# Second and third attention of an eight-layer kernel: sums of exponentials first, interleaved projections, layernorm entry by halves

**Profiler page.** One profiled execution on the slowest core, in us unless ns is written; L12 is line 12 of the kernel. 1 busy time (PEld: TensorE's weight loads), 2 busy tenths in 40 slices (PEclk: granted clock), 3 DMA queues, 4 the chain that ended last, 5 costly groups with the idle time before them and its releaser, 6 DMA issues.

```text
span 663.1 us, 7544 instructions
## 1 busy us (share of the span) xinstructions
PE 496.4 (75%) x2654; PEld 306.3 (46%) x2664; DVE 309.8 (47%) x784; ACT 180.1 (27%) x367; POOL 148.8 (22%) x167
## 2 busy tenths in 40 slices
PE   5997974898378876865688886857999578743884
PEld 2676652575144543443355543424333246631663
DVE  4895765034415544576122232556344379650221
ACT  2552451342122210200233343312121144301431
POOL 5000001775200000000466521000000023305542
PEclk9997597799658775787999998768999899955998
DMA  7600200344200000102377530002010400022110
GB/s 239 215 1 6 61 1 9 87 149 168 70 1 0 1 1 0 37 1 79 113 228 229 129 96 0 1 1 101 13 36 24 168 1 0 1 64 72 47 31 4
DMA packets 30103, 41.22 MB, mean 62 GB/s; under 512 B 7220, under 2 KB 23997, under 8 KB 29938
## 3 DMA queue, kind: packets, MB, share of 16 engines
q1 hardware_dynamic: 24482, 33.17, 15.2%
q0 software_dynamic: 5296, 7.17, 5.2%
q10 hardware_dynamic: 288, 0.39, 0.2%
HBM read 33.80 MB, written 7.63 MB: 62 GB/s over the span
## 4 chain that ended last, share of the span: by engine, by line
PE 43%; DVE 26%; issue 14%; DMA 5%; ACT 5%; POOL 5%; POOLq 0%; SPq 0%; DVEq 0%; ACTq 0%
PE bank L1029 3%; DMA xgr<-rows,idx 3%; PE bank L1037 3%; PE bank L779 3%; PE bank L1075 2%; DVE ind L2069 2%; PE bank L1079 2%; PE bank L885 2%; DVE PT L1823 2%; POOL rstd L446 2%; PE bank L1071 2%; PE bank L817 2%; PE bank L941 2%; PE bank L872 2%; DVE lg L1745 2%
## 5 line engine op out<-in xcount | busy, mean ns | idle before, releaser
L446 POOL TENSOR_TENSOR rstd<-ve,neghalf 128x8 f32<-128x8 f32 x8 | 13.2, 1654 | 283.6 <-DVE ve L1639 283.6
L959 PE MATMUL bank<-zero_bf 128*128 128x512 bf16 x95 | 32.6, 502 | 33.3 <-issue 12.7
L1301 ACT ACTIVATE PT<-bank 128x512 f32<-128x512 f32 (+1 forms) x52 | 28.4, 579 | 32.0 <-PE bank L1241 20.6
L2156 DVE SCALAR_TENSOR_TENSOR PT<-bank,xgr,sg 128x512 f32<-128x512 f32 x16 | 12.0, 751 | 48.6 <-ACT sg L1536 48.6
L959 PEld LDWEIGHTS bank<-zero_bf 128*128 128x128 bf16 x104 | 11.6, 121 | 48.4 <-issue 23.3
L684 PE MATMUL bank<-A,xaT 128*128 128x512 f32 x64 | 32.2, 628 | 2.4 <-ACT xaT L1301 2.4
L2185 DVE TENSOR_TENSOR PT<-bank,sg 128x352 f32<-128x352 f32 x15 | 7.9, 524 | 45.5 <-ACT sg L1570 45.5
L491 POOL DMA_INDIRECT xgr<-rows,idx x16 | 15.7, 982 | 56.3 <-DVE idx L1999 51.7
L469 POOL DMA_INDIRECT A<-rows,from_row x15 | 14.4, 962 | 49.4 <-DVE from_row L1985 45.1
L1029 PE MATMUL bank<-pr,wbig 128*128 128x320 f32 x64 | 24.7, 473 | 0.7 <-ACT pr L1301 0.7
L2112 DVE TENSOR_TENSOR PT<-bank,sg 128x512 f32<-128x512 f32 x16 | 11.1, 692 | 29.7 <-ACT sg L1487 29.7
(11 more groups left out here) (395 smaller groups left out, 1155.6 us busy)
## 6 DMA issues: line engine op xcount, KB each, us to landing
wbig<-in_fw SPq DMA_DIRECT2D x16, 768.0 KB, 4.5
wbig<-in_fw SPq DMA_DIRECT2D x8, 544.0 KB, 5.3
wbig<-in_fw SPq DMA_DIRECT2D x8, 512.0 KB, 3.7
wbig<-in_aw SPq DMA_DIRECT2D x1, 2048.0 KB, 9.4
rows<-xn SPq DMA_DIRECT2D x3, 512.0 KB, 3.7
wbig<-in_fw SPq DMA_DIRECT2D x8, 192.0 KB, 2.3
choices<-rowpad SPq DMA_DIRECT2D x1, 1024.0 KB, 14.5
lg<-choices SPq DMA_DIRECT2D x4, 256.0 KB, 3.6
```

Of the source, the lines that this page charges most:

```text
L446: pool.tensor_tensor(out=rstd[:, :], in0=ve[:, :], in1=neghalf[:, :], op=ALU.pow).then_inc(S("ln_rstd"), 1)
L959: pe.matmul(bank[free][:, :], zero_bf[:, 0:P], zero_bf[:, :], start=True, stop=True)
L1301: return act.activation(dst, src, ACT.Copy)
```

**Starting point.**

- runs: 677.31 us median of 3 (671.31 to 681.23)
- profiled execution: 664.8 us, of which 663.1 us from the first to the last instruction
- mean granted TensorE clock in it: 0.844
- busy share of that span: PE 75%, DVE 47%, ACT 27%, POOL 22%
- second attention, first add to last statistics: 171.97 to about 260.4 us
- third attention, keys to last statistics: 383.2 to about 448.4 us

**Reference program.**

```
x = x + attn0(layernorm(x), ctx)     x = x + ffn0(layernorm(x))   top 2 of 8 experts, capacity
x = x + attn1(ctx, ctx, layernorm(x)) x = x + ffn1(layernorm(x))  16 experts choose their tokens
x = x + attn2(layernorm(x), ctx)     x = x + ffn2(layernorm(x))   top 2 of 16 experts, all computed
x = x + attn3(layernorm(x), ctx)     x = x + ffn3(layernorm(x))   top 1 of 8 experts
```

**Patch.**

- **Sums first.** In both attentions the products with ones become a step `sums` of their own, ahead of `values`, and raise the semaphore `o2_mm` on their own; the reciprocal waits for the sums alone, the multiplication for the values. In the third attention the sums move to bank 7.
- **Interleaving.** In the second attention `row_scores` is split: features(b+2) goes ahead of project(b), then row_scores k = 0, sums(b+1), row_scores k = 1, values(b+1). In the third attention `query` is split into `turn` and `queries`; ACT takes the exponentials of batch 0 ahead of the second copy of queries and loads its exp table ahead of the loop by a one-column activation. DVE's statistics of a batch are taken one batch later, ahead of norm_x.
- **Halves.** At both entries the first half's add, statistics, variance and rsqrt run before the second half's; the second half's statistics follow norm_x of batches 0 and 1. There are two rsqrt instructions of four tiles in place of one of eight.
- **Fillers.** 16 products of zeros at the second attention's entry, started by the first half's transfer, and 2, 4, 3, 5 and 2 between the steps of batch 0; at the third's 8, and groups of half width (256 columns): 4, 4, 10 and 6.
- **Copies.** The eight copies of `keys3` move from DVE to ACT, four copies of the third attention's values (`values2`) from ACT to DVE.

```diff
             def attention1():
-                pe.wait_ge(S("y_in1"), 32)
-                keep_busy(11, 7)
+                pe.wait_ge(S("y_in0"), 32)
+                keep_busy(16, 7)
...
+                def sums(b):
+                    if b >= 1:
+                        pe.wait_ge(S("res2"), 2 * b)
+                    for c in range(2):
+                        for i in range(4):
+                            if c == 0:
+                                pe.wait_ge(S("exp2"), 4 * b + i + 1)
+                            mm = pe.matmul(bank[7][32 * i:32 * i + 32, c * 256:(c + 1) * 256], ones1[:, :, :].rearrange("p s n -> p (s n)"),
+                                           pe2[b % 2][:, i, c * 256:(c + 1) * 256], start=True, stop=True, skip_group_check=True)
+                    mm.then_inc(S("o2_mm"), 1)
...
                 query(0)
+                keep_busy(2, 6)
                 features(0)
-                row_scores(0)
+                keep_busy(4, 6)
+                row_scores(0, 0)
+                keep_busy(3, 6)
+                row_scores(0, 1)
+                keep_busy(5, 6)
                 turn_max(0)
+                keep_busy(2, 6)
                 for b in range(-1, B):
...
                     if b + 1 < B:
                         scores(b + 1)
+                    if b + 2 < B:
+                        features(b + 2)
                     if b >= 0:
                         project(b)
                     if b + 2 < B:
-                        features(b + 2)
-                        row_scores(b + 2)
+                        row_scores(b + 2, 0)
+                    if b + 1 < B:
+                        sums(b + 1)
+                    if b + 2 < B:
+                        row_scores(b + 2, 1)
                     if b + 1 < B:
                         values(b + 1)
...
                 def norm_out(b):
-                    dve.wait_ge(S("o2_mm"), b + 1)
+                    dve.wait_ge(S("o2_mm"), 2 * b + 1)
                     dve.reciprocal(rd1, bank[7][:, :].rearrange("p (c q) -> p c q", c=2)).then_inc(S("rd2"), 1)
                     dve.wait_ge(S("rd2"), b + 1)
+                    dve.wait_ge(S("o2_mm"), 2 * b + 2)
...
             def attention2():
-                query(0)
+                keep_busy(8, 6)
+                turn(0)
+                keep_half(4)
+                queries(0)
+                keep_half(4)
+                turn(1)
                 scores(0)
-                query(1)
+                queries(1)
                 pe.wait_ge(S("v2"), 4)
+                keep_half(10)
                 for b in range(B):
                     if b + 1 < B:
                         scores(b + 1)
+                    if b + 2 < B:
+                        turn(b + 2)
+                    if b == 0:
+                        keep_half(6)
+                    sums(b)
                     values(b)
                     if b + 2 < B:
-                        query(b + 2)
+                        queries(b + 2)
                     project(b)
...
+            def half_variances(h):
+                tiles = slice(4 * h, 4 * h + 4)
+                dve.tensor_scalar(ve[:, tiles], mv[:, tiles, 1], EPS, None, ALU.add).then_inc(S("ln_var"), 1)
...
-                    if layer == 2:
-                        keys3()
...
-                    variances(2 * layer)
+                    if layer in (1, 2):
+                        if layer == 2:
+                            values2()
+                        add_half = add_choices if layer == 1 else add_outputs1
+                        add_half(0)
+                        half_stats(0)
+                        half_variances(0)
+                        add_half(1)
```

More of the change, by code:

```diff
@@ L809, in values @@
                         pe.wait_ge(S("ob2"), b)
[L810 to L816, removed]
[L817 to L818 removed]
+                    for c in range(2):
+                        for i in range(4):
+                            mm = pe.matmul(bank[6][32 * i:32 * i + 32, c * 256:(c + 1) * 256], vb1[:, b, 4 * c + i].rearrange("p s n -> p (s n)"),
+                                           pe2[b % 2][:, i, c * 256:(c + 1) * 256], start=True, stop=True, skip_group_check=True)
                     mm.then_inc(S("o2_mm"), 1)
@@ L959, in keep_busy, with keep_half @@
                     pe.matmul(bank[free][:, :], zero_bf[:, 0:P], zero_bf[:, :], start=True, stop=True)
+            def keep_half(n):
+                for _ in range(n):
+                    pe.matmul(bank[6][:, 0:256], zero_bf[:, 0:P], zero_bf[:, 0:256], start=True, stop=True)
             def open_sums():
@@ L1372, in keys3, with proj_out, keys_out @@
             def keys3():
-                for q in range(4):
+                def proj_out(c):
+                    act.wait_ge(S("proj"), 12 + c + 1)
+                    if c >= 4:
+                        act.wait_ge(S("kmm"), 24 + 2 * ((c - 4) // 2) + 2)
+                    copy(kT3[:, c % 4, :], bank[3 + c % 2][:, 0:BK]).then_inc(S("projT"), 1)
+                def keys_out(q):
                     act.wait_ge(S("kmm"), 24 + 2 * q + 2)
@@ L1471, in attention2 @@
                         act.activation(pe2[b % 2][:, i, :], bank[i][:, :], ACT.Exp, scale=SCALE[2]).then_inc(S("exp2"), 1)
-                    if b + 2 < B:
-                        query(b + 2)
+                act.activation(table_try[:, :], neghalf[:, 0:1], ACT.Exp)
+                turned(0)
+                queries(0)
+                turned(1)
+                exps(0)
+                queries(1)
+                for b in range(B):
+                    if b + 2 < B:
+                        turned(b + 2)
+                    if b + 1 < B:
+                        exps(b + 1)
+                    if b + 2 < B:
+                        queries(b + 2)
             def normed(layer):
@@ L1844, in attention1 @@
                     residual(b)
[L1845 to L1847 removed]
+                batch_stats(B - 1)
             def attention2():
```

157 lines of the change are left out of this document (89 added, 68 removed).

**Effect.** New time over old: 0.954, so faster.

Four runs of the changed kernel gave 637.03 us as median (635.89 to 642.88), four of the kernel before on the same chip 674.31 (667.29 to 681.23); the ratio is 0.954, 95% interval 0.943 to 0.965 (ratios here leave disturbed runs out, so they are not quite those of the medians). Faster, as forecast, and by 12 us more than the 649 us written down; the range of 634 to 665 holds it.

The account below looks back on a forecast made before the run. PE (43% of the chain) and DVE (26%) were taken to bound the kernel, PE slow rather than idle. Terms 7.8 + 6.1 + 1.8 + 6.5 + 5.6 = 27.8 us off 664.8 gave 637.0, carried over to 649 us; range 634 to 665.

Parts of the forecast that it names:

- second entry, first transpose: Second attention's entry: halves bring the first transpose sooner, limited by 16 fillers; 0.6 to 2.0 us, taken as 1.5.
- second entry, from there to the first reciprocal: Second attention, 180 to 196.5 us: fillers raise PE's clock from 0.50 to full; gain 6.3 us.
- two full turns: Second attention's loop: reordering cuts each turn from 17.53 to 14.5 us; gain 6.1, ends 8.9 and -6.1.
- last turn: Second attention's last turn: half of the sums and values, 3.68 us, goes behind the reciprocal; gain 1.8 us.
- third entry: Third attention's entry: earlier transpose and exponentials, hidden table load, sums first, less fillers; 5.6 to 7.4 us, taken as 6.5.
- third loop and tail: Third attention's three intervals: 27.48 us falls to 21.9, at 7.3 each; gain 5.6, ends 8.9 and -5.5.
- the lower ends of my bounds: Loops at full clock: the chain of waits alone gives 13.1 us per second-attention turn, 6.2 per third-attention interval.
- full clock throughout: Rival, chance 0.15: both loops at full clock, turns of 13.1 and 6.2 us; gain 34.5, 642 us.
- Power and adds: Rival, chance 0.08: at the entries POOL's power and DVE's adds exclude each other, costing at most 0.7 us; 650 us.
- Slower: Rival, chance 0.05: clock 0.50 from the entry on, half-clock fillers become the bound; -9.6 us, 687 us.
- clock as before: Rival, chance 0.24: 0.50 at the second entry, loops at 0.71 and 0.66; gain 13.5 us, 663.5 us.

Follow-up runs that it names:

- e5: Kernel before with only the second attention's new fillers (16 from the first half's transfer, 2, 4, 5, 2 between steps); 660.96 us.
- e8: Changed kernel with DVE's norm_x between the two maxima, statistics behind the multiplication, and in the third attention statistics ahead of the reciprocal; 630.59 us.
- e2: Changed kernel with PE's old order in the second attention's loop (project, features, both row scores, sums, values); 648.8 us.
- e10: The changed kernel again, unaltered, for comparison; median of four runs 641.59 us, ratio to the kernel before 0.966.
- e9: Changed kernel with the second attention's fillers as before: 11, begun at the second half's transfer, none between the steps of batch 0; 645.4 us.
- e1: Changed kernel without the fillers between the steps of batch 0 in both attentions; the 16 and 8 ahead of the first transposes stay; 641.62 us.
- e3: Changed kernel with the sums behind the values in both attentions, the reciprocal waiting for both; 648.42 us.
- e6: Changed kernel with the eight copies of the keys back on DVE; 639.53 us.
- e7: Changed kernel without the early exp table load ahead of the third attention's loop; 641.42 us.
- e4: Changed kernel with the layernorm of both entries over all eight tiles at once, as before, and one rsqrt; 647.49 us.

**Why the prediction came out as it did.**

The forecast's terms against the two traces, us gained:

| term | forecast | measured |
|---|---|---|
| second entry, first transpose | 1.5 | 3.03 |
| second entry, from there to the first reciprocal | 6.3 | 5.78 |
| two full turns | 6.1 | 10.07 |
| last turn | 1.8 | 1.94 |
| third entry | 6.5 | 8.15 |
| third loop and tail | 5.6 | 8.84 - 0.38 |
| sum | 27.8 | 37.4 |

**The step that was mis-sized is the loops' clock.** I carried the 0.71 of the earlier trace rows over to the new turn and took 14.5 us, and for the third attention 7.3, midway to the clock of 0.66. Both ran at 1.00, and there the lower ends of my bounds were right: 13.1 and 6.2 worked out, 12.76 and 12.24, 5.90 to 6.43 measured. These two terms are 7.2 of the 9.6 us by which the sum fell short (4.0 and 3.2). The rival "full clock throughout" (642 us) described the loops, and I had set it lower for a bad reason: that the clock was 0.71 "with PE as busy". A mean between two levels says how long PE was at each, not that the work asks for it; e5 runs the same steps at 1.00.

**The chain itself was right.** Reciprocal 3.28, multiplication 0.70, then 5.83 us from projection to the second row scores (5.87 by my rows), maxima, statistics and norm_x: 12.76. That statistics ahead of norm_x count in full is what e8 takes back; the second turn is 0.5 shorter because no norm_x is left. e5 against after shows what is not clock in the first two turns: 13.83 to 12.76 and 13.82 to 12.24. That it is less than e2's 1.9 fits the statistics, about 1 us, which the change put on the path and which lay elsewhere before; no run has that move alone.

**Second entry.** Halves gave 3.0 instead of 1.5 us, since the clock rose within the 16 zeros and they took 5.17 and not 7.2. How soon it rises is not the kernel's doing alone: in e10, the same kernel, the gain is 2.3. That the longer fillers bring the rise is well supported: in all twelve traces with 16 zeros the clock rose within them, 2.8 to 5.9 us after the first add, and in the two with 11 (before and e9) it was at 0.50 until the first transpose. e9 loses 5.1 us at the first reciprocal; the fillers between steps alone are worth 2.9 (e1).

**Last turn: right size, wrong cause.** I gave 1.8 us to the values that go behind the reciprocal. e3 has neither that nor sums first and gains 2.90, with the last turn at 1.00 throughout (0.75 before). So most of it is the clock. In after the clock falls before the sums, which then take 1.07 us more than in e3, the whole of the 0.96 by which its turn is longer. With the clock up, sums first loses nothing: from multiplication to reciprocal this turn takes 4.71 us in e8, 4.93 in e3. Whether the sums' wait on the residual, which I had named and priced at nothing, lets the clock fall is open.

**Third attention.** The entry's parts: copies off DVE 1.6 at the first reciprocal (e6), the table 0.64 (e7, I had 1.28), sums first 0.9 (e3), the half-width fillers -0.7 (e1). Halves gave nothing there (e4), because the eight fillers that follow the keys end later than either norm_x. The remainder, of the 8.15, is not taken apart by a run; it holds the exponentials' new place and the clock. In the loop sums first earns 0.25 us in the one interval where e3 ran at 1.00; the rest of e3's loss came with a lower clock and is not shown to be the order's.

**Power and adds.** The timeline of the second entry has them together, as the earlier trace rows could not:

```profile
188.56 1.41 DVE L2239 TENSOR_TENSOR x<-lg,x 128x512 f32<-128x512 f32 x2
188.80 1.35 POOL L454 TENSOR_TENSOR rstd<-ve,neghalf 128x4 f32<-128x4 f32 x1 [7.40 <-DVE ve L1714]
...
192.92 1.01 POOL L454 TENSOR_TENSOR rstd<-ve,neghalf 128x4 f32<-128x4 f32 x1 [2.77 <-DVE ve L1714]
```

The two adds take 0.70 each, as alone, so DVE does not wait for the power. The power takes 0.34 more than the one at 192.92, when no add runs. The third entry, where one add meets the power, shows what that is; first e8, where both begin together, then after, where the power begins 0.05 us ahead of the add:

```profile
379.78 1.60 POOL L454 TENSOR_TENSOR rstd<-ve,neghalf 128x4 f32<-128x4 f32 x1 [7.39 <-DVE ve L1714]
379.78 0.69 DVE L2247 TENSOR_TENSOR x<-x,lg 128x512 f32<-128x512 f32 x1
```

```profile
385.09 1.05 POOL L454 TENSOR_TENSOR rstd<-ve,neghalf 128x4 f32<-128x4 f32 x1 [7.23 <-DVE ve L1714]
```

In every trace where the power begins behind an add it ends 1.59 to 1.60 us after that add's start, however late it began itself (1.34 to 1.60 us long). Where it begins first it takes 1.04 or 1.05, and the add keeps its 0.69. So the power waits for the add under way, and an add does not wait for the power. The Trainium skill's page "SBUF — State Buffer", section "Who interferes with whom", lets such a pair contend for an exclusive lock; the traces agree for the power behind an add, and do not for an add behind the power. Half of the rival's mechanism happened, then, at 0.34 us in the second entry instead of add, power and add in turn. It cost nothing in after, where the zeros end later than the first norm_x.

**Slower, or clock as before.** The zeros did set the first transpose, but not at half clock throughout: with 1.00 from 190.7 to about 240 us the condition of that rival, 0.50 from the entry on, was not met. The turns above 16 us that would have meant "clock as before" came in no run of the new code, not even with the old order (e2).

**What to carry to other kernels.**

A mean granted clock of 0.7 is a mixture of two levels: cut the stretch finer, work out the turn at the upper level too, and give that end its full chance when a change makes PE's work denser or keeps it running ahead of the loop. Then follow the slow engine's queue rather than its busy time: here DVE's small steps stood behind its last wait instead of in it, which was worth 1.5 and 1.0 us per turn, against the 1.9 of reordering PE. And before a difference between two runs is put down to an edit, compare the clock of the same stretch in both: most of e3's 5.0 us in the third attention, and all of its lead in the last turn of the second, lie where the two clocks differ.

**What the runs showed of the hardware.**

- The same instruction order ran at a mean clock of 0.71 in one execution and at 1.00 in another (the turns of before and of e5), with PE's waits alike. In e5 the level was mixed up to the first reciprocal (0.84 from 189.4 to 210.9 us) and then held for two turns.
- The same 16 zeros at the same entry code do not always take the same time, even in the same kernel (after and e10). The first transpose came 5.0 to 5.2 us after the first add in five traces, where the clock rose 2.8 to 3.5 us after that add, and 5.8 to 6.4 in five others, where it rose after 4.7 to 5.9 (mean clock up to the transpose 0.66 to 0.72 in the former, 0.53 to 0.60 in the latter).
- POOL's power over four columns took 1.01 us alone, 1.64 to 1.68 over eight. Behind a DVE add with both inputs in SBUF (128x512, 0.69 us) it ended 1.59 to 1.60 us after the add's start; the add was never longer for it.
- In the first expert layer PE stood for 5.57 to 8.54 us in every trace but that of before, thirteen in all. In eleven the profile shows no wait for it, in e3 and e4 (8.35 us) one on ACT. No cause was found.
